# PE scales the first feature chunk with diagonal matrices, and the normalising work is dealt out anew

**Profile.** How to read it: one execution, slowest core, us unless ns; L and a number is a source line. 1 busy time by engine, 2 the same in 40 slices (tenths; PEclk the granted TensorE clock), 3 DMA queues, 4 the chain that set the end, 5 groups by cost and what they waited for, 6 DMA issues and landing times.

```text
span 438.6 us, 6723 instructions
## 1 busy us (share of the span) xinstructions
PE 398.2 (91%) x1892; PEld 332.7 (76%) x1892; DVE 355.2 (81%) x837; ACT 237.1 (54%) x482; POOL 132.6 (30%) x169
## 2 busy tenths in 40 slices
PE   7999999999999999999999999999999997565730
PEld 7887888888888888888888888888888887454630
DVE  3788698787878787878787878787868988999994
ACT  5536254545454545454545454545454318899993
POOL 0040434040404040404040404040400006999992
PEclk9999999999999999999999999999999999969795
DMA  8920643525252525252525252525354728999868
GB/s 300 370 99 1 263 164 150 191 96 191 96 191 96 191 96 191 96 191 96 191 96 191 96 191 96 185 102 185 102 182 178 299 107 336 365 418 421 374 253 325
DMA packets 12524, 85.09 MB, mean 194 GB/s; under 512 B 1632, under 2 KB 1632, under 8 KB 2528
## 3 DMA queue, kind: packets, MB, share of 16 engines
q1 hardware_dynamic: 10208, 68.18, 40.8%
q0 software_dynamic: 2304, 16.78, 10.7%
HBM read 68.18 MB, written 16.78 MB: 194 GB/s over the span
## 4 chain that ended last, share of the span: by engine, by line
PE 80%; DVE 11%; POOL 3%; issue 2%; DMA 1%; ACT 0%; POOLq 0%; SPq 0%; DVEq 0%
PE bank L900 27%; PE bank L901 26%; PE bank L902 26%; DVE arena L850 4%; DVE arena L873 4%; POOL arena L346 2%; DMA arena<-adj_t_dram 1%; POOL arena L376 1%; PE bank L1048 1%; DVE alo L562 1%; DVE router_rows L850 0%; DVE more L850 0%; PE bank L907 0%; DVE xlo L562 0%; DVE router_rows L873 0%
## 5 line engine op out<-in xcount | busy, mean ns | idle before, releaser
L900 PE MATMUL bank<-ahi,xhi 128*128 128x512 f32 x256 | 101.2, 395 | 1.5 <-DVE alo L562 1.5
L901 PE MATMUL bank<-alo,xhi 128*128 128x512 f32 x256 | 99.8, 390 | 0.0
L902 PE MATMUL bank<-ahi,xlo 128*128 128x512 f32 x256 | 99.6, 389 | 0.0
L900 PE MATMUL bank<-thi,whi 128*128 128x512 f32 x240 | 93.5, 389 | 0.0
L901 PE MATMUL bank<-tlo,whi 128*128 128x512 f32 x240 | 93.4, 389 | 0.0
L902 PE MATMUL bank<-thi,wlo 128*128 128x512 f32 x240 | 93.4, 389 | 0.0
L290 POOL DMA_DIRECT2D arena<-w_dram x16 | 9.2, 577 | 264.7 <-issue 264.7
L426 ACT ACTIVATE thi<-bank 128x512 fp32r<-128x512 f32 x64 | 37.7, 597 | 78.2 <-PE bank L902 77.7
L562 DVE TENSOR_TENSOR xlo<-arena,xhi 128x512 fp32r<-128x512 f32 x64 | 42.4, 717 | 27.7 <-ACT xhi L395 22.6
L415 ACT ACTIVATE whi<-arena 128x512 fp32r<-128x512 f32 x60 | 32.9, 620 | 57.4 <-DMA arena<-w_dram 57.4
L601 DVE TENSOR_TENSOR tlo<-bank,thi 128x512 fp32r<-128x512 f32 x64 | 43.4, 686 | 23.7 <-ACT thi L426 23.6
(11 more groups left out here) (126 smaller groups left out, 541.5 us busy)
## 6 DMA issues: line engine op xcount, KB each, us to landing
arena<-x_dram SPq DMA_DIRECT2D x30, 1024.0 KB, 4.8
arena<-w_dram POOLq DMA_DIRECT2D x16, 1024.0 KB, 5.1
arena<-adj_t_dram SPq DMA_DIRECT2D x15, 1024.0 KB, 4.8
out_dram<-arena SPq DMA_DIRECT2D x12, 1024.0 KB, 8.3
out_dram<-arena SPq DMA_DIRECT2D x3, 512.0 KB, 4.8
router_rows<-router_dram SPq DMA_DIRECT2D x1, 1026.0 KB, 11.8
arena<-adj_t_dram SPq DMA_DIRECT2D x2, 512.0 KB, 6.8
more<-x_dram SPq DMA_DIRECT2D x1, 1024.0 KB, 4.8
```

Of the source, the lines that this page charges most:

```text
L900: nc.tensor.matmul(dst, shi, mhi, start=start, stop=False)
L901: nc.tensor.matmul(dst, shi, mlo, start=False, stop=False)
L902: return nc.tensor.matmul(dst, slo, mhi, start=False, stop=stop)
```

**Timings so far.**

- median of three executions: 440.2 us (440.08 to 440.66)
- the profiled execution: 440.06 us
- its span, from first to last instruction: 438.6 us
- busy: PE, DVE, ACT, POOL: 91%, 81%, 54%, 30% of the span
- second stage: last product to end of span: from about 362 us to 438.6 us

**Computes.**

```python
scores = x.mean(axis=1) @ router_w + router_b
top1 = argmax(scores, -1)                       # one expert for each graph
out = adj @ (x @ expert_w[top1])                # (16, 512, 512), float32
mean, var = statistics of out over all graphs and nodes of one expert, by feature
y = relu((out - mean[top1]) * rsqrt(var[top1] + 1e-5) * gamma[top1] + beta[top1])
x = layernorm(x + y, axis=-1, eps=1e-5)
```

**Change tried.**

- PE takes the first chunk of each batch from p = 2 on as it was kept. Instead of a transpose it multiplies the chunk with a diagonal matrix of the expert's scales, and adds, in the same PSUM bank, a product of ones with a diagonal matrix of the shifts. So PE does 12 transposes and 8 matmuls of 128x128 in a batch, where it did 16 transposes; POOL scales three chunks.
- The eight diagonal matrices (two for each of four experts) are made once, six on DVE and two on ACT. They take the place of the tile `more`, a row of x; nine rows instead of ten have a place of their own, and row 9 is loaded in the second stage.
- PE reads the expert's number of each batch into a register. The loop of PE over batches is unrolled.
- For batches 0 to 11, normalising goes V,V,P,A in even and V,V,V,P in odd batches, where it went V,V,V,A.
- Stores of the last four batches go out in pieces, where it was the last two (the third from last in one piece).

```diff
-    AHEAD = 8
+    AHEAD = 7
-        more = sb("more", [P, SLOT])
+        diagonal = sb("diagonal", [P, 2, E, P])
...
-        BY_PIECE = 3
-        pieces = [((0, 4),), ((0, 2), (2, 2)), ((0, 2), (2, 1), (3, 1))]
+        BY_PIECE = 4
+        pieces = [((0, 2), (2, 2))] * (BY_PIECE - 1) + [((0, 2), (2, 1), (3, 1))]
...
-        scaled_by = ["VVVA"] * (B - 4) + ["VPPP", "VPPP", "VPPV", "VVVA"]
+        scaled_by = ["VVPA", "VVVP"] * ((B - 4) // 2) + ["VPPP", "VPPP", "VPPV", "VVVA"]
...
             sp.wait_ge(loaded_w, 16 * (B - 1))
+            sp.wait_ge(racc_done, E * B)
             load_rows(8)
-            sp.wait_ge(racc_done, E * B)
-            load_rows(9)
...
             for p in range(2, B - AHEAD):
-                sp.wait_ge(aff_p, C * (p - 1))
+                sp.wait_ge(aff_p, (C - 1) * (p - 1))
+                sp.wait_ge(turned, C * (p + 1))
                 load_rows(p + AHEAD)
                 store_rows(p - 2)
...
                 pool.wait_ge(turned, C * (p - 1))
-                for c in range(C):
+                for c in range(1, C):
                     nc.gpsimd.tensor_scalar(slot(RING0 + q, c), slot(OUT0 + j, c), ...
...
+            def diagonal_matrix(s, e):
+                nc.vector.tensor_scalar(diagonal[:, s, e, :], ident[:, :], ab[:, 0, e, s, 0:1], None,
+                                        ALU.mult).then_inc(diagonal_done[s], 1)
...
-            def turn(pair, q, first=False):
+            def turn(p):
+                q, j = p % 2, order[p]
...
+                    e = pe.value_load(top1[0:1, j:j + 1], min_val=0, max_val=E - 1)
+                    pe.wait_ge(aff_p, (C - 1) * (p - 1))
                 for n in range(C):
+                    dst, nodes = bank[C * q + n], slice(n * P, (n + 1) * P)
+                    if p >= 2:
+                        pe.wait_ge(summed, C * (p - 2) + n + 1)
+                        nc.tensor.matmul(dst[:, 0:P], slot(OUT0 + j, 0)[:, nodes], diagonal[:, 0, bass.ds(e, 1), :]...,
+                                         start=True, stop=False)
+                        nc.tensor.matmul(dst[:, 0:P], ones[:, :], diagonal[:, 1, bass.ds(e, 1), :]...,
+                                         start=False, stop=True)
+                    for k in range(0 if p < 2 else 1, C):
                         mm = nc.tensor.transpose(dst[:, k * P:(k + 1) * P], ...
```

More of the change, by code:

```diff
@@ L66, in build @@
         whi_last, wlo_last = split_part("whi_last", 2), split_part("wlo_last", 3)
-        more = sb("more", [P, SLOT])
         router_rows = sb("router_rows", [P, E * H + E])
         def slot(s, c=None, n=1):
-            if isinstance(s, int) and s >= MORE:
-                rows = (more, router_rows)[s - MORE]
-                return rows[:, 0:SLOT] if c is None else rows[:, c * N:(c + n) * N]
+            if isinstance(s, int) and s == MORE:
+                return router_rows[:, 0:SLOT] if c is None else router_rows[:, c * N:(c + n) * N]
             if c is None:
@@ L157, in build @@
         var_done, std_done = sem("var_done"), sem("std_done")
+        diagonal_done = [sem(f"diagonal_{name}_done") for name in ("scale", "shift")]
+        diagonal_a = sem("diagonal_a")
         term_step, mean_step, scale_done = sem("term_step"), sem("mean_step"), sem("scale_done")
@@ L182, in row_slot @@
                 return OUT0 + B - 2 + p
-            return X0 + p - 2 if p < 6 else T0 + p - 6 if p < 8 else MORE + p - 8 if p < 10 else OUT0 + p - 10
+            return X0 + p - 2 if p < 6 else T0 + p - 6 if p < 8 else MORE if p == 8 else OUT0 + p - 9
         def coef(s, c, j):
@@ L496, in final @@
                 if p < B - 1:
-                    act.wait_ge(nmr_done, p + 1)
+                    act.wait_ge(nmr_done, finals("A", p))
                 else:
@@ L538, in _ @@
             root(1)
+            act.wait_ge(ident_set, 2)
+            for e in range(2):
+                nc.scalar.activation(diagonal[:, 1, e, :], ident[:, :], ACT.Identity,
+                                     scale=ab[:, 0, e, 1, 0:1]).then_inc(diagonal_a, 1)
             act.wait_ge(coef_done, 2)
@@ L834, in _ @@
             scales(0)
+            dve.wait_ge(scale_done, 1)
+            dve.wait_ge(ident_set, 2)
+            for e in range(E):
+                diagonal_matrix(0, e)
             last_stats(3)
@@ L840, in _ @@
             affine(0, 2)
+            for e in range(2, E):
+                diagonal_matrix(1, e)
             def rows(p, before=True):
@@ L1035, in turn_first @@
                     mm.then_inc(turned, 1)
-            def turn(pair, q, first=False):
-                j = pair * 2 + q
-                if first:
+            def turn(p):
+                q, j = p % 2, order[p]
+                if p < 2:
                     pe.wait_ge(aff_a, 7)
                 else:
-                    pe.wait_ge(aff_p, C * (j - 1))
-                for n in range(C):
[L1045 to L1048, removed]
+                    if p == 2:
+                        pe.wait_ge(diagonal_done[0], E)
+                        pe.wait_ge(diagonal_done[1], E - 2)
+                        pe.wait_ge(diagonal_a, 2)
+                    e = pe.value_load(top1[0:1, j:j + 1], min_val=0, max_val=E - 1)
+                    pe.wait_ge(aff_p, (C - 1) * (p - 1))
+                for n in range(C):
+                    dst, nodes = bank[C * q + n], slice(n * P, (n + 1) * P)
+                    if p >= 2:
+                        pe.wait_ge(summed, C * (p - 2) + n + 1)
+                        nc.tensor.matmul(dst[:, 0:P], slot(OUT0 + j, 0)[:, nodes], diagonal[:, 0, bass.ds(e, 1), :].rearrange("p e f -> p (e f)"),
+                                         start=True, stop=False)
+                        nc.tensor.matmul(dst[:, 0:P], ones[:, :], diagonal[:, 1, bass.ds(e, 1), :].rearrange("p e f -> p (e f)"),
+                                         start=False, stop=True)
+                    for k in range(0 if p < 2 else 1, C):
+                        mm = nc.tensor.transpose(dst[:, k * P:(k + 1) * P],
                                                  arena[:, (RING0 + q) * SLOT + k * N + n * P:][:, 0:P], ident[:, :])
@@ L1056, in _ @@
             turn_first()
[L1057 to L1060, removed]
+            for p in range(1, B):
+                turn(p)
 def kernel(x, adj, L0_gnn_router_w, L0_gnn_router_b, L0_gnn_expert_w, L0_gnn_bn_gamma, L0_gnn_bn_beta):
@@ L1077 @@
     }
-    nc = bacc.Bacc("TRN2", target_bir_lowering=False, num_devices=1, dynamic_dma_scratch_size=2048)
+    nc = bacc.Bacc("TRN2", target_bir_lowering=False, num_devices=1, dynamic_dma_scratch_size=4096)
     aps = [nc.dram_tensor(f"{k}_dram", v.shape, mb.dt.float32, kind="ExternalInput").ap() for k, v in layout.items()]
```

**Forecast.** The prediction took DVE first and POOL at the end as the bound, then the transfers; 1.5 us on DVE and 1.6 us in the last batches left about 2.5 us, so 437.7 us, range 435.6 to 441.2 us.

**Effect.** Faster: a run takes 0.51% less time than it did.

The changed kernel took 437.94 us (437.77 to 438.34) beside 440.2 us (440.01 to 440.66) of the kernel before, five runs each: a ratio of 0.9949, 95% interval 0.9938 to 0.9961. Its profiled span is 436.6 us, where it was 438.6 us.

A forecast was written before the change was run, and what follows sets the result against it.

The forecast's parts named there:

- the two gains that it was added up from: Second stage: perhaps 1.5 us from DVE's fewer normalised chunks, and some 1.6 us from POOL's fewer scaled chunks in the last batches.
- DVE loses one normalised chunk in each of six even batches, 2.9 us, of which 1.5 us come through: Second stage, DVE: six chunks of 0.48 us each fewer, 2.9 us; POOL holds DVE back and lets perhaps 1.5 us through.
- It comes out even: POOL, batches 0 to 11: one scaled chunk (0.83 us) less, one normalised chunk of nearly that length more.
- In the last batches POOL is on the chain, and two scaled chunks less give 1.6 us: Last batches: POOL, on the chain of waits, loses two scaled chunks and gets nothing in return, some 1.6 us gained.
- One row more to move, and little more than 3 us to gain, then the transfers end the kernel: Second stage transfers: 1 MB more, 2.5 us at 423 GB/s; open shares can take it, leaving little more than 3 us.
- PE's turn 3.4 us, under a batch's 4 us: PE in each batch: 12 transposes at 0.12 us and 8 matmuls at 0.24 us, 3.4 us by estimate.
- The strongest way to the other side: PE's clock at 0.50 in some stretches: turn 6.8 us, each stretch costing 2 us or more, ending near 442 us; slower 0.21.

**Why the prediction was right in its time and wrong in where the gain comes from.**

The forecast was 437.7 us, measured were 437.94 us. That the time came out is luck: neither of the two gains that it was added up from came (0 in place of 1.5 and of 1.6 us), an effect that it had at nothing brought 3.5 us, and the loss at the transfers was about 1.2 us where its sum left 0.6 us.

**The main cause.** What made the kernel faster is that POOL does one scaled chunk less in each batch, and so no longer stretches DVE's normalising by running beside it. When nothing disturbs it, DVE begins a group of normalising every 3.88 us. Counted from the start of such a group, POOL's two small operations and four scaled chunks ended 4.3 us later (389.87 to 394.2 us in the kernel before), so POOL ran on into the next group, which took 2.14 us in place of 1.45 us; over batches 0 to 11 three chunks took 1.45 to 2.45 us. With three chunks the same work ends after 3.6 us (391.75 to 395.35 us), POOL waits for DVE, and with the old dealing every group but the first takes 1.45 us. Taking only that one chunk from POOL in the kernel before, with nothing added anywhere (so the first chunk of features is left out), ended the computing at 429.24 us, where the whole change ended it at 429.28 us and the kernel before at 432.75 us; the time was 436.12 us beside 440.3 us.

**"DVE loses one normalised chunk in each of six even batches, 2.9 us, of which 1.5 us come through": wrong.** Nothing came through. With the old dealing put back into the changed kernel it took 438.24 us, at a ratio of 0.9951 to the kernel before, against 0.9949 for the whole change, and the computing ended at 429.23 us. The six chunks are saved, but POOL with a normalised chunk more is at work beside DVE's groups again: in one batch its own normalised chunk ran from 406.90 us and its scaling from 407.99 us, beside a group of DVE from 407.21 to 408.86 us. Two chunks of DVE mostly take 1.19 us and three 1.65 us, where they take 1.00 and 1.45 us alone, and the first two groups 1.47 and 2.42 us. The twelve groups sum to 18.1 us, 3.4 us above the 14.7 us that they would take undisturbed (6 x 1.00 + 6 x 1.45); with the old dealing they sum to 17.9 us, 0.5 us above 17.4 us (12 x 1.45). So 2.9 us more of stretching stand against 6 x 0.45 = 2.7 us saved.

**"It comes out even" on POOL, so that DVE is only held back: wrong.** As a count of work it is nearly right (one chunk of 0.8 us less and one of 0.8 us more), but what POOL costs DVE hangs on when it runs, not on how long it is busy. The forecast took DVE's 1.45 us from one batch, the shortest, and put the stretching of the others, up to 2.45 us, at nothing; that term was the whole gain. The new dealing alone, without PE's part, kept POOL busy through the whole 4.58 us of a batch and took 444.49 us against 440.68 us.

The Trainium skill, page "SBUF — State Buffer", section "SBUF: two separate sides", says that DVE and GpSimd have one pair of ports in common, that a DVE instruction in a two-port mode, or with two inputs in SBUF against a GpSimd operation that reads SBUF, wants it, and that whoever starts first has it for its whole instruction while the other is blocked. The trace agrees in who is hit: the normalising, which goes from SBUF to SBUF, is stretched, and the relu-and-add, with one input in PSUM, keeps its step of 0.61 us beside POOL. That the normalising runs in a two-port mode no run here shows. The trace does not agree in how much: wholly one after another, three chunks of DVE (1.45 us) and three of POOL (2.26 us where no normalising runs beside them) would by estimate take 3.7 us, and the worst group, with the new dealing alone, took 2.88 us while POOL did about three chunks.

**"In the last batches POOL is on the chain, and two scaled chunks less give 1.6 us": wrong.** From the start of the group of batch 11 to the end of the last computation it took 14.18 us before (418.57 to 432.75) and 14.37 us after (414.91 to 429.28); the 0.2 us more are the group of batch 11 itself (1.65 us, where it was 1.45 us). POOL was named by the chain of waits, but DVE had no gap there either; as the chain gives each piece of time to one engine only, it hid that another would hold the end as well.

**"One row more to move, and little more than 3 us to gain, then the transfers end the kernel": right in kind, too small in size.** The computing gained 3.5 us and the kernel 2.3 us, so 1.2 us were lost behind the last computation. The forecast had no number for this loss; its terms of 1.5 and 1.6 us less the 2.5 us that it ended with leave 0.6 us for it. Without the load of that row the changed kernel took 437.19 us, beside 437.99 us on the same chip with the load (and with the last stores cut as before the change, which made no difference that shows), and the end of the span came 6.0 us behind the last computation in place of 7.3 us.

**"PE's turn 3.4 us, under a batch's 4 us": right.** It takes 3.36 us. The strongest way to the other side, a clock of 0.50, did not come: the granted clock stood at 1.00 through all the turns.

**What to carry to other kernels.**

Before counting what a chunk of work costs on a new engine, look at the spread of the same instruction on its neighbour: here one group took 1.45 us and another of the same shape 2.45 us, and what ran beside the second was POOL's scaling. Two engines that disturb each other can be kept apart, as here, by making the round of one shorter (3.5 us) than the other's (3.88 us), so that a wait holds it in step. And where the transfers have a share of 1.00 to the end, look for bytes to keep out of that stretch before taking off more computing: here one megabyte less gave 0.8 us.

**What the runs showed of the hardware.**

The disturbance goes both ways. With POOL held in step, DVE's group began first and kept its 1.45 us, and POOL's operations were the longer ones: one on 128x4 numbers took 0.50 us beside DVE's normalising and 0.20 us beside other work (changed kernel, old dealing), and the three scaled chunks that began in the last 0.4 us of the group took 2.56 us, against 2.26 us for three where no normalising ran beside them.
PE's granted clock stayed at 1.00 when each batch gave it 3.36 us of work instead of 1.96 us, in all four kernels that have the added matmuls; in the three without them it fell in some stretches of 5 us, to 0.50, 0.50 and 0.65 at the lowest. The loop over batches was unrolled together with the matmuls, so which of the two keeps the clock up was not separated. Nothing in the time hung on it: with POOL's chunk taken out alone the clock fell to 0.65, a turn of PE took 3.67 us, and the computing still ended at 429.24 us.
